# Index copy for the gathers of a graph layer: from GpSimd to ScalarE, one batch ahead

**Profiler page.** How to read it: one execution, slowest core, us unless ns; L and a number is a source line. 1 busy time by engine, 2 the same in 40 slices (tenths; PEclk the granted TensorE clock), 3 DMA queues, 4 the chain that set the end, 5 groups by cost and what they waited for, 6 DMA issues and landing times.

```text
span 5732.0 us, 109329 instructions
## 1 busy us (share of the span) xinstructions
PE 4695.1 (82%) x21799; PEld 3488.3 (61%) x21800; DVE 4035.9 (70%) x7800; ACT 2555.1 (45%) x6983; POOL 3213.7 (56%) x3264
## 2 busy tenths in 40 slices
PE   5979999988879799988999788899899983229990
PEld 3467777777744677777777446777677762217660
DVE  4568888777878688788888787788787878800008
ACT  0155655555610565565555115555565653302210
POOL 2167777777711777777777117777777761140004
PEclk9999999999989899999999899999999995559995
DMA  5477777777733777777777338777777763321214
GB/s 156 146 227 231 231 230 228 230 227 229 227 115 133 233 229 229 229 232 231 230 228 218 116 131 244 229 228 232 229 229 229 231 201 110 113 92 60 90 50 132
DMA packets 555951, 1091.15 MB, mean 190 GB/s; under 512 B 92317, under 2 KB 353869, under 8 KB 555872
## 3 DMA queue, kind: packets, MB, share of 16 engines
q0 software_dynamic: 246976, 814.13, 47.3%
q1 hardware_dynamic: 301696, 269.65, 15.7%
q10 hardware_dynamic: 7200, 6.56, 0.3%
HBM read 969.02 MB, written 122.43 MB: 190 GB/s over the span
## 4 chain that ended last, share of the span: by engine, by line
POOL 39%; issue 26%; PE 16%; DVE 13%; DMA 3%; POOLq 1%; DVEq 1%; ACT 1%; SPq 0%; ACTq 0%
POOL s_ring L869 37%; PE psQ L1047 4%; PE psQ L608 4%; PE psT L622 2%; PE psA L622 2%; DMA s_ring<-kv_dram,s_idxb 2%; PE psA L1131 2%; PE psQ L1075 1%; DVE s_ring L1371 1%; DVE s_ring L1372 1%; DVE s_W L1334 1%; DVE s_zr L1335 1%; DVE s_W L1331 1%; DVE s_W L1330 1%; DVE s_W L1329 1%
## 5 line engine op out<-in xcount | busy, mean ns | idle before, releaser
L869 POOL DMA_INDIRECT s_ring<-kv_dram,s_idxb x2640 | 2872.6, 1088 | 902.4 <-issue 768.1
L1075 PE MATMUL psQ<-s_qring,s_OH 128*128 128x264 f32 x5280 | 1508.0, 412 | 163.0 <-DVE s_prod L1422 143.4
L1131 PE MATMUL psA<-s_W,s_G 128*128 128x272 f32 x5280 | 1509.7, 412 | 96.8 <-DVE psA L1506 92.2
L1416 DVE TENSOR_TENSOR s_prod<-psQ,s_ring 128x1024 f32<-128x1024 f32 x660 | 806.8, 1222 | 687.7 <-DMA s_ring<-kv_dram,s_idxb 490.0
L1075 PEld LDWEIGHTS psQ<-s_qring,s_OH 128*128 128x128 f32 x5280 | 963.2, 197 | 337.6 <-issue 189.7
L1131 PEld LDWEIGHTS psA<-s_W,s_G 128*128 128x128 f32 x5280 | 917.6, 194 | 243.8 <-issue 135.9
L916 ACT ACTIVATE s_G<-s_iota_r,s_ndl 128x128 f32<-128x128 f32 x2640 | 882.3, 392 | 12.9 <-PE psA L1055 10.7
L1431 DVE TENSOR_REDUCE s_alpha<-s_prod 128x32 f32<-128x1056 f32 x660 | 827.1, 1253 | 23.8 <-DVE s_prod L1422 0.3
L969 ACT ACTIVATE s_acc<-psA x1320 | 517.7, 392 | 726.2 <-PE psA L1118 703.6
L1495 DVE TENSOR_TENSOR s_W<-s_ring,s_PP 128x1024 f32<-128x1024 f32 x660 | 806.5, 1222 | 36.9 <-PE psA L1131 15.0
L931 ACT ACTIVATE s_OH<-psG 128x512 f32<-128x512 f32 x660 | 394.0, 597 | 611.1 <-PE psG L1064 609.5
(11 more groups left out here) (235 smaller groups left out, 4477.7 us busy)
## 6 DMA issues: line engine op xcount, KB each, us to landing
s_qring<-qx_dram SPq DMA_DIRECT2D x1320, 132.0 KB
s_ring<-kv_dram,s_idxb POOLq DMA_INDIRECT x2640
qx_dram<-s_ring POOLq DMA_DIRECT2D x75, 521.0 KB, 4.3
kv_dram<-s_ring POOLq DMA_DIRECT2D x75, 512.0 KB, 3.2
s_G<-qx_dram SPq DMA_DIRECT2D x75, 257.0 KB, 2.8
s_res<-res_dram SPq DMA_DIRECT2D x165, 64.5 KB
slots_dram<-s_prod POOLq DMA_DIRECT2D x16, 512.0 KB, 9.6
s_ring<-in_w SPq DMA_DIRECT2D x16, 512.0 KB, 4.6
```

The costliest lines, as they stand in the source:

```text
L869: pool.indirect_dma_start(kv[:, an.r, t, :], None, kv_dram, bass.IndirectOffsetOnAxis(ap=idxb[:, an.r, t:t + 1], axis=0)).then_inc(kv_in[a ...
L1075: last = pe.matmul(psQ[:, j, 0:QW], OH[:, j, :], qring[:, 2 * x.i + h, :], start=True, stop=True)
L1131: last = pe.matmul(here, G[:, q.r, q.i * J + j, :], W[:, q.half, j, :, :].rearrange("p h w -> p (h w)"), start=False, stop=True, skip_grou ...
L1416: dve.tensor_tensor(prod[:, :, :, 0:HD], split(psQ[:, :, 0:D]), split(kv[:, x.r, x.tiles, 0:D]), ALU.mult).then_inc(s["k_used"], 1)
```

**Old kernel.**

- time, median of 3 runs: 5718.53 us (5707.18 to 5736.49)
- profiled execution: its time, its span: 5733.96 us, 5732.0 us
- busy PE, DVE, GpSimd, ACT: 82%, 70%, 56%, 45%
- chain that ended last: POOL 39%, issue 26%, PE 16%, DVE 13%
- largest part of the chain by line: gathers, L869, 37%
- index copies, L865: 165, median 206 ns

**Task.**

```python
q = (x @ p['Wq'] + p['bq']).reshape(n, heads, d)
k = (x @ p['Wk'] + p['bk']).reshape(n, heads, d)
v = (x @ p['Wv'] + p['bv']).reshape(n, heads, d)
...
kj = k[src] + e
vj = v[src] + e
alpha = jnp.einsum('ehd,ehd->eh', q[dst], kj) / jnp.sqrt(jnp.asarray(d, x.dtype))
m = jax.ops.segment_max(alpha, dst, num_segments=n)
ex = jnp.exp(alpha - m[dst])
denom = jax.ops.segment_sum(ex, dst, num_segments=n)
w = ex / (denom[dst] + EPS)
out = jax.ops.segment_sum(w[:, :, None] * vj, dst, num_segments=n)
```

**Patch.** GpSimd's copy and its stop before it are gone; GpSimd still waits until the index list of its batch is written. ACT writes the list of the batch after the current one in the third turn (`i == 2`) of each batch, after the weight columns of that turn.

```diff
                         pool.wait_ge(s["v_used"], x.n + 1)
                         if i == 0:
-                            held(pool)
-                            pool.tensor_copy(idxb[:, an.r, :], srcV[:, ds(x.t, T)]).then_inc(s["idx_done"], 1)
                             pool.wait_ge(s["idx_done"], an.g + 1)
                         held(pool)
...
+                def copy_indices(bn):
+                    if bn is None:
+                        return
+                    act.activation(idxb[:, bn.r, :], srcV[:, ds(bn.B * T, T)], ACT.Copy).then_inc(s["idx_done"], 1)
...
                         weight_columns(newer)
                         if i == 1:
                             copy_factors(batch(-1))
+                        if i == 2:
+                            copy_indices(batch(1))
                         retire(newer, 0, words[1])
```

**Predicted.** GpSimd was taken to set the pace at 22.9 us a batch; a ring of 24.6 to 25.8 us was to add 1.7 to 2.9 us, taken as 2.1 us or 350 us over 165 batches, giving 6070 us, range 5940 to 6190 us.

**Effect.** The edit cost 11.9% of the run time.

| | before | after |
|---|---|---|
| time, median of 4 runs | 5727.51 us (5707.18 to 5740.62) | 6408.55 us (6399.66 to 6417.47) |
| span of the profiled execution | 5732.0 us | 6415.5 us |
| mean granted clock of TensorE | 0.924 | 0.859 |

The kernel is slower: ratio 1.1193, 95% interval 1.1152 to 1.1233. That is 681 us, or 681 / 165 = 4.13 us for each batch. The forecast had the direction, but 2.1 us a batch and a range that ended at 6190 us.

The account below looks back on a forecast made before the run.

Parts of the forecast that it names:

- GpSimd's gathers set the pace: Edge loops: GpSimd's 2640 gathers, busy 2872.6 us and idle 902.4 us before them, take 22.9 us for each of 165 batches.
- the gap between two batches: On GpSimd: 0.21 us copy and 0.81 us idle against 0.30 us between gathers; removal saves 0.72 us a batch, 119 us.
- The copy ends near 4 us after GpSimd needs it: ScalarE's copy, behind the third turn's weight columns, ends near 1513.6; GpSimd is ready at 1509.75; gathers start near 1514.3, not 1510.76.
- The wait is paid in every batch: ScalarE's third turn waits through TensorE and DVE for the second turn's score product, which waits for the same batch's gathers.
- The ring: Product to copy 11.0 us, to first gather 0.7, eight gathers 9.7 to 10.9, to their use 3.2: 24.6 to 25.8 us.
- TensorE was in the sum only with its durations: ScalarE's third turn waits through TensorE and DVE, inside the 11.0 us from product to copy; no clock change is priced.
- GpSimd's stretched gathers and DVE's waits might shrink: Rival: ScalarE's third turn comes before GpSimd is ready, 119 us are kept, 5600 us; chance of faster by over 0.5%: 0.07.

**Why the direction was right and the size wrong.**

The main cause: the copy stands too late in ScalarE's program, behind work of its third turn that GpSimd had never waited for. GpSimd idles 6.63 us at the start of a batch, gathers come late, TensorE runs dry for 3.4 us and its clock then falls to half. The kernel went from 5727.51 to 6408.55 us. With the copy left on GpSimd and only this wait added it took 6399.29 us; with ScalarE's copy placed two turns earlier, 5556.86 us. With TensorE's pause filled, so that the clock stayed up, the late copy cost 326 us; the lower clock cost 351 us more.

The forecast took its durations from one batch of the kernel before, whose granted clock (third number from the end) was 1.00:

```profile
1502.66:1525.41 22.75, 20.37 (x108) 16.07 (x107) 18.67 (x33) 13.79 (x39) 17.43 (x17) 1.00 0.78 230
```

- *GpSimd's gathers set the pace, and the gap between two batches is worth 0.72 us each, 119 us.* Right for the gap, too low for the whole gain: with the copy on ScalarE in the first turn the kernel gained 175 us, and next to nothing but issue, 0.31 us each, stood before the gathers.
- *The copy ends near 4 us after GpSimd needs it.* Right in kind, short in size. The copy ended 4.77 us after DVE's rescaling of the sums began, which releases the third turn (1503.54 to 1508.31), against some 4.8 us in the trace of the kernel before (1508.79 to 1513.6). But GpSimd was done with its gathers at 1502.48 and so waited 5.83 us for the list, not the 3.85 us read off (1509.75 to 1513.6), because the batch had stretched while GpSimd's own 16 gathers had not. Its idle time up to the first gather was 6.59 us on average (1060.9 / 161), and 3.84 us (613.9 / 160) with the pause filled.
- *The wait is paid in every batch, since the third turn itself waits for gathers of the same batch.* Right: the chain of waits after goes round that ring once in 27.38 us (1503.54 to 1530.92).
- *The ring takes 24.6 to 25.8 us, 2.1 us a batch above 22.9.* Right in size at full clock, in part by luck, and here the sum broke off. With ten unused matmuls filling TensorE's pause the clock stayed at 1.00, the ring took 25.00 us in the trace (1505.02 to 1530.02), and the kernel 6057.38 us: 326 us or 1.97 us a batch above the kernel before, against 2.1 us and 6070 us forecast. The ring was meant to close over the gathers of the second quad, eight of them; in the chain of waits it closes over the first four, whose product in the first turn waited 4.32 us. The sum came out all the same because the way from that product to the product of the second turn took 4.87 us (1519.03 to 1523.90), about half of the 9.7 to 10.9 us put down for eight gathers. The product of the second turn still waited 0.60 us for its own gathers, so the two ways are nearly level.
- *TensorE was in the sum only with its durations from that one batch, all of them at a granted clock of 1.00.* This is the step that failed: the ring was priced as if the clock would not change. The term that was left out is the clock: after the pause TensorE ran 5.30 us at 0.50, and four matmul pieces took 2.10 us, not 1.13 us. It is worth 6408.55 - 6057.38 = 351 us, 2.13 us a batch, about as much again as the late gathers that set it off. These matmuls lay on the ring, since DVE waits for each expanded `q`.
- *GpSimd's stretched gathers and DVE's waits might shrink so far that the 119 us are kept.* Gathers did shorten, from a mean of 1088 to 1007 ns, 81 ns x 16 = 1.3 us a batch, which was far from enough.

**What to carry to other kernels.**

Before a producer is moved to another engine, find the turn in which the consumer needs its result, and what the new engine waits for by then in program order; one batch ahead by index may still be late in time, and where that work waits for the consumer, the delay comes back in every round. The same copy cost 12% in the third turn and gained 3% in the first. When a forecast stall leaves TensorE idle, price the work behind the stall at the lower clock too, and test that price by filling the pause with matmuls that nobody reads.

**What was not expected of the hardware.**

In the changed kernel TensorE at 2.4 GHz stood idle for 3.51 us, and the matmuls behind that were granted 1.2 GHz for 5.30 us, though TensorE was busy for 5.21 us of them. Shorter pauses of the kernel before did not all end alike. In one batch TensorE stood idle for 2.64 us and went on at full clock:

```profile
3607.80 1.13 PE L1075 MATMUL psQ<-s_qring,s_OH 128*128 128x264 f32 x4 [2.64 <-DVE s_prod L1422]
```

```profile
3607.80:3613.00 5.20, 4.81 (x25) 3.60 (x26) 5.02 (x11) 0.99 (x2) 4.07 (x4) 1.00 0.75 206
```

In another it stood idle for 2.70 us, and the clock was 0.50 soon after; the second group of four matmul pieces took 2.02 us:

```profile
2298.81 1.57 PE L1075 MATMUL psQ<-s_qring,s_OH 128*128 128x264 f32 x4 [2.70 <-DVE s_prod L1422]
...
2300.97 2.02 PE L1075 MATMUL psQ<-s_qring,s_OH 128*128 128x264 f32 x4
```

```profile
2299.40:2302.70 3.30, 3.30 (x11) 1.94 (x9) 2.16 (x6) 0.40 (x1) 2.69 (x3) 0.50 0.74 215
```

So the kernel before lost some clock too, and these runs do not show what decides in a single pause. The kernels differ in how much they lost: over the gathers of the first layer the mean granted clock was 0.97 before, 0.87 after the change, and 0.98 with the pause filled by 2.39 us of matmuls without use.
